# A two-layer graph attention kernel: the last 1024 rows as two groups of 512, close stages, three tiles of layer 2 summed in PSUM

## The diff under test

The last 1024 rows of layer 1 become two groups of 512 rows, each of 8 jobs of 1024 neighbours by 512 rows, with the adjacency for them laid out so on the host. The stages behind a group stand at half slots (two per job), and those of the last two whole-slot groups stand closer (CLOSE). Layer 2's tile 13 and 14 are masked late and, with tile 15, multiplied straight into the six PSUM banks that layer 1 leaves, and are reduced once; the sums of tiles 0 to 12 are weighted ahead of that. Tile 15's compare is shared by ScalarE and VectorE. The check's verdict is formed per partition, and one matmul with ones counts the partitions. Some of the ORs for the check of the entries are put off to the end. The helpers' sizes (rows_of, table, columns, sums and others) follow the group's size; those lines are left out here.

```diff
 IG = 1024
 NB = IG // P
-LB = 4
+TILE = 4096
+LB = TILE // IG
 HALVES = NB // LB
+GROUPS = tuple((b, 8) for b in range(0, 56, 8)) + ((56, 4), (60, 4))
...
-K_SUMS, K_SCALE, K_VALUE, K_EXP, K_X1, K_CENTRE = 1, 2, 3, 4, 5, 5
-K_SQUARE, K_VAR, K_NORM, K_TURN, K_COPY, K_COLS = 6, 6, 7, 8, 9, 9
-K_REF, K_F, K_GF, K_HI, K_LO = 10, 10, 10, 11, 11
+SUMS, SCALE, VALUE, EXPS, X1, SQUARE, NORM, TURN, RECT, MULT, COPY, COLS, FACT, GF, HI, LO = range(16)
+USUAL = (2, 4, 6, 8, 10, 12, 13, 14, 14, 15, 16, 17, 18, 19, 20, 21)
+CLOSE = (2, 3, 4, 4, 5, 6, 6, 6, 8, 8, 8, 9, 10, 10, 10, 11)
+STAGES = (USUAL,) * 6 + (CLOSE,) * 2
+SECOND = tuple((16 * q + 16 + a, 16 * q + 16 + b, 16 * q + 16 + c) for q in range(6)
+               for a, b, c in ((9, 10, 11), (15, 15, 16))) + ((118, 118, 119), (121, 121, None), (127, None, None))
+LAST_TILES = (13, 14, 15)
 K_SROW, K_SROW_COPY = 5, 6
-K_SROW1 = 10
-L_COMPARE, L_ABOVE, L_UNITS = (10, 16), (11, 16), (12, 17)
...
-    NG = JB // NB
-    LOADS = NG * HALVES
-    JOBS = NG * LOADS
-    KEPT = LOADS
-    CHUNKS = 2 * NB
-    BANKS = 6
+    MB, NG = JB // NB, len(GROUPS)
+    KEPT = JB // LB
+    FULL = MB - 1
+    jobs_of = [JB * blocks * P // TILE for _, blocks in GROUPS]
+    first_job = [sum(jobs_of[:g]) for g in range(NG + 1)]
+    JOBS = first_job[NG]
+    banks_of = [-(-2 * blocks // 3) for _, blocks in GROUPS]
+    first_bank = [sum(banks_of[:g]) for g in range(NG + 1)]
+    BANKS = banks_of[0]
+    TILES = JB // LB
+    UNITS = NB * LAST_TILES[0]
...
+        spare = xs[:, NB:NB + 2 * TILE // (4 * F)].rearrange("p n f -> p (n f)").bitcast(U8)
+        part = xs[:, 40:49].rearrange("p n f -> p (n f)")[:, 0:NB * E].rearrange("p (n e) -> p n e", e=E)
+        G8 = xs[:, 49:58].rearrange("p n f -> p (n f)")[:, 0:HB * C2].bitcast(F16).rearrange(
+            "p (n c t e) -> p n c t e", n=HB, c=2, t=2)
...
+        def masks_of(tile):
+            if tile == TILES - 1:
+                return a1[:, (JOBS - 3) % RING], a2[:, (JOBS - 3) % RING]
+            where = spare if tile == LAST_TILES[0] else late
+            return where[:, 0:TILE], where[:, TILE:2 * TILE]
...
+                if g < FULL:
+                    source = adj[g][j // HALVES][j % HALVES]
+                else:
+                    source = adj[FULL][j][g - FULL]
+                pool.dma_start(by_block(load_tile(n), g).bitcast(FP8), source, max_dma_last_dim=RUN).then_inc(semaphore, 16)
...
-                for b in range(LB):
-                    r = nc.scalar.activation(a1[:, s % RING, b], srow_of(0, g), ACT.Relu,
-                                             bias=bigd[0][:, LB * l + b:LB * l + b + 1], scale=BIG)
+                to = by_block(a1[:, s % RING], g)
+                blocks, rows = to.shape[1], to.shape[2]
+                for b in range(blocks):
+                    r = nc.scalar.activation(to[:, b], srow_of(0, g)[:, 0:rows], ACT.Relu,
+                                             bias=bigd[0][:, blocks * l + b:blocks * l + b + 1], scale=BIG)
                 r.then_inc(c_ready, 1)
...
-            def second_compare(q, h):
-                if (q, h) == (0, 0):
+            def second_compare(tile, blocks):
+                if tile == 0:
                     act.wait_ge(a2_ready, KEPT + EARLY)
                     act.wait_ge(srow_ready, srow_count(1, 0))
+                elif tile == TILES - 1:
+                    act.wait_ge(jobs_done, JOBS - 2)
+                elif tile == LAST_TILES[0]:
+                    act.wait_ge(centred, MB + 5)
                 else:
-                    act.wait_ge(unitsL, NB * (2 * q + h))
-                act.wait_ge(cols_copied, NG + q + 1)
-                for b in range(LB):
-                    j = NB * q + LB * h + b
-                    r = nc.scalar.activation(a1L[:, b], srow1[:], ACT.Relu, bias=bigd[1][:, j:j + 1], scale=BIG)
+                    act.wait_ge(unitsL, min(UNITS, NB * tile))
+                act.wait_ge(cols_copied, MB + group_of_tile(tile) + 1)
+                to = by_block(masks_of(tile)[0], 0)
+                for b in blocks:
+                    r = nc.scalar.activation(to[:, b], srow1[:], ACT.Relu, bias=bigd[1][:, LB * tile + b:LB * tile + b + 1],
+                                             scale=BIG)
                 r.then_inc(cL_ready, 1)
...
+            q = NG - 1
+            group_exps(q)
+            square(MB + q)
+            rectify(MB + q)
+            copy_wh(MB + q)
+            factors(MB + q)
+            second_compare(TILES - 1, (0,))
+            high_part(MB + q)
+            second_compare(TILES - 1, (1,))
+            span_exps(1)
             for h in range(2):
                 exps(NG + 1 + h, slice(h * HB, (h + 1) * HB))
-            act.wait_ge(span_ready, 1)
-            nc.scalar.activation(span[:, :, 1], span[:, :, 0], ACT.Exp).then_inc(span_exp, 1)
...
+            def last_products(tile):
+                q = group_of_tile(tile)
+                pe.wait_ge(lo_ready, MB + q + 1)
+                pe.wait_ge(a2L_ready, tile + 1)
+                masks = [by_block(t, 0) for t in masks_of(tile)]
+                for u in range(NB):
+                    for n in range(LB):
+                        for c in range(2):
+                            k = 2 * u + c
+                            first = tile == LAST_TILES[0] and n == 0 and k % 3 == 0
+                            if first:
+                                g = NG - 2 if k // 3 < BANKS - banks_of[NG - 1] else NG - 1
+                                pe.wait_ge(sums_read, first_bank[g + 1])
+                            r = nc.tensor.matmul(chunk(0, k), masks[c][:, n, u * P:(u + 1) * P].bitcast(FP8),
+                                                 table(MB + q)[:, LB * tile + n - GROUPS[q][0], c].rearrange("p t e -> p (t e)"),
+                                                 start=first, stop=False, skip_group_check=True)
+                            if tile == TILES - 1 and n == LB - 1 and (k % 3 == 2 or k == 2 * NB - 1):
+                                r.then_inc(last_banks, 1)
...
+            half_products(JOBS - 1, 0)
+            half_products(JOBS - 1, 1)
+            q = NG - 1
+            last_products(LAST_TILES[0])
+            last_products(LAST_TILES[1])
+            turn(MB + q)
+            multiply(MB + q)
+            sum_nodes(1)
+            last_products(LAST_TILES[2])
+            pe.wait_ge(flags_ready, 1)
+            pe.wait_ge(csum_ready, 2)
+            nc.tensor.matmul(S[1][:, 0:3], ones[:], flags[:], start=True, stop=True).then_inc(counted, 1)
...
+            def second_compare(tile, blocks):
+                dve.wait_ge(jobs_done, JOBS - 2)
+                dve.wait_ge(cols_copied, MB + NG)
+                to = by_block(masks_of(tile)[0], 0)
+                for b in blocks:
+                    j = LB * tile + b
+                    r = ts(to[:, b], srow1[:], negd[1][:, j:j + 1], 255.0, ALU.is_gt, ALU.mult)
+                r.then_inc(cL_dve, 1)
+                dve.wait_ge(cL_dve, 1)
...
+            def judge(layer):
+                f, m, r = fits[:, layer], most[:, layer], ref[:, layer]
+                dve.wait_ge(most_ready, layer + 1)
+                ts(f[:, 1:2], m[:, 0:1], r[:, 1:2], None, ALU.is_ge)
+                ts(f[:, 2:3], m[:, 2:3], r[:, 3:4], None, ALU.is_le)
+                ts(f[:, 3:4], m[:, 1:2], D_TOP, None, ALU.is_le)
+                ts(f[:, 4:5], m[:, 0:1], -D_TOP, None, ALU.is_ge)
+                ts(flags[:, 1 + layer:2 + layer], m[:, 2:3], WH_LEAST, None, ALU.is_ge)
+                dve.wait_ge(span_exp, layer + 1)
+                then(ts(f[:, 0:1], span[:, layer:layer + 1], r[:, 4:5], F1_RANGE, ALU.mult, ALU.is_le))
...
+            def raise_flags():
+                nc.vector.tensor_reduce(flags[:, 0:1], fits[:].rearrange("p l f -> p (l f)"), AX.X,
+                                        ALU.min).then_inc(flags_ready, 1)
+            def decide():
+                dve.wait_ge(counted, 1)
+                then(ts(verdict[:, 0:1], S[1][0:1, 0:1], float(P), None, ALU.is_ge))
+                then(ts(verdict[:, 1:3], S[1][0:1, 1:3], 1.0, None, ALU.is_ge))
+                then(nc.vector.tensor_reduce(verdict[:, 3:4], verdict[:, 0:3], AX.X, ALU.min))
+                nc.vector.tensor_copy(fast_int[0:1], verdict[:, 3:4])
+            def partial_sums():
+                dve.wait_ge(addedL, UNITS)
+                dve.wait_ge(ab_ready, 2)
+                both = sumsL.rearrange("p u c t e -> p (u c) t e")
+                r = both[:, :, 0]
+                then(tts(r, both[:, :, 0], both[:, :, 1], ALU.add))
+                then(tts(r, r, ab[1][:].rearrange("p u c -> p (u c)").unsqueeze(2).broadcast_to([P, 2 * NB, E]), ALU.mult))
+                then(tts(part, sumsL[:, :, 0, 0], sumsL[:, :, 1, 0], ALU.add))
+            def mean_rows():
+                dve.wait_ge(csum_ready, 2)
+                rows = sumsL[:, :, 0, 0]
```

(142 more changed lines are left out.)

544 lines of the change are left out of this document (264 added, 280 removed).

## The program it belongs to

```python
h = relu(layernorm(x))                       # x: 8192 x 64
x = x + gat(h, adj, W0, a0)
h = relu(layernorm(x))
x = x + gat(h, adj, W1.T, a1)

def gat(h, adj, W, a):                       # adj: 8192 x 8192 int32, symmetric, sparse
    Wh = h @ W
    e = leaky_relu((Wh @ a1)[:, None] + (Wh @ a2)[None, :], 0.2)
    attention = softmax(where(adj > 0, e, -9e15), axis=1)
    return elu(attention @ Wh)
```

## The kernel as it stood

| | before |
|---|---|
| time, median of 3 runs | 899.4 us (896.5 to 899.58) |
| the profiled execution's own time | 897.43 us |
| its span, slowest core | 895.6 us (cores: 889.3 to 895.6) |
| DVE busy | 715.9 us, 80% |
| ACT busy | 678.0 us, 76% |
| PE busy | 660.7 us, 74% |
| DMA, moved | 71.05 MB; the adjacency's queue takes 89.9% of the engines' span |
| granted TensorE clock, by core | 0.897 to 0.910 |

### One profiled run, no edit

One profiled execution on the slowest core, in us unless ns is written; L12 is line 12 of the kernel. 1 busy time (PEld: TensorE's weight loads), 2 busy tenths in 40 slices (PEclk: granted clock), 3 DMA queues, 4 the chain that ended last, 5 costly groups with the idle time before them and its releaser, 6 DMA issues.

```text
span 895.6 us, 22211 instructions; the slowest of 8 cores (889.3 to 895.6 us)
## 1 busy us (share of the span) xinstructions
PE 660.7 (74%) x9571; PEld 640.3 (71%) x9571; DVE 715.9 (80%) x977; ACT 678.0 (76%) x746; POOL 97.1 (11%) x154
## 2 busy tenths in 40 slices
PE   1488887959888787868887887867886877767331
PEld 0488887949788787768787877867876867767331
DVE  3589879868987998689977998688976789687646
ACT  1499999987979787888879786879779778774230
POOL 4321000200010000100010000100010000100000
PEclk9999999999999989979999899989899899989566
DMA  9999999999999999999999999999999999990000
GB/s 143 82 86 86 85 87 88 85 86 87 86 87 86 86 86 85 87 86 87 86 87 87 87 82 88 87 87 86 86 87 88 83 88 86 87 82 4 1 0 15
DMA packets 19254, 71.05 MB, mean 79 GB/s; under 512 B 2128, under 2 KB 2512, under 8 KB 19024
## 3 DMA queue, kind: packets, MB, share of 16 engines
q0 software_dynamic: 18432, 67.12, 89.9%
q1 hardware_dynamic: 576, 2.36, 1.0%
q10 hardware_dynamic: 144, 0.10, 0.1%
HBM read 270.63 MB, written 0.26 MB: 302 GB/s over the span
## 4 chain that ended last, share of the span: by engine, by line
DMA 35%; DVE 25%; ACT 16%; issue 15%; PE 8%; POOL 1%; POOLq 0%; DVEq 0%; ACTq 0%; SPq 0%
DMA ring<-adj 33%; ACT a L391 10%; DVE a L767 6%; DVE a L773 6%; PE acc L559 4%; ACT late L405 4%; DVE entries L761 2%; PE S L573 2%; DMA xs<-x 2%; DVE R L805 2%; PE S L535 1%; DVE late L790 1%; DVE late L778 1%; DVE R L825 1%; POOL stats L293 1%
## 5 line engine op out<-in xcount | busy, mean ns | idle before, releaser
L391 ACT ACTIVATE a<-srow,bigd 128x1024 uint8<-128x1024 f32 x512 | 543.8, 1140 | 98.7 <-PE acc L559 98.7
L559 PE MATMUL acc<-G,a 128*128 128x130 f16 x8192 | 542.8, 229 | 40.1 <-DVE a L773 39.2
L559 PEld LDWEIGHTS acc<-G,a 128*128 128x128 fp8e4 x8192 | 523.3, 102 | 45.8 <-DVE a L773 32.4
L767 DVE TENSOR_TENSOR a<-ring,a 128x1024 uint32<-128x1024 uint32 x107 | 130.8, 1222 | 95.2 <-DMA ring<-adj 63.9
L573 PE MATMUL S<-late 128*128 128x130 f16 x1024 | 91.0, 242 | 106.5 <-issue 68.6
L573 PEld LDWEIGHTS S<-late 128*128 128x128 fp8e4 x1024 | 73.6, 108 | 114.3 <-issue 112.9
L773 DVE TENSOR_TENSOR a<-ring,a 128x1024 uint32<-128x1024 uint32 x107 | 130.5, 1220 | 0.0
L761 DVE TENSOR_TENSOR entries<-entries,ring 128x1024 uint32<-128x1024 uint32 x107 | 130.4, 1219 | 0.0
L288 POOL DMA_DIRECT2D ring<-adj x107 | 57.2, 535 | 593.6 <-DVE a L773 587.5
L405 ACT ACTIVATE late<-srow,bigd 128x1024 uint8<-128x1024 f32 x64 | 68.1, 1135 | 12.9 <-PE S L573 12.9
L790 DVE TENSOR_TENSOR late<-late,S 128x260 f32<-128x260 f32 x120 | 48.4, 421 | 12.7 <-PE S L573 12.5
(11 more groups left out here) (131 smaller groups left out, 374.7 us busy)
## 6 DMA issues: line engine op xcount, KB each, us to landing
ring<-adj POOLq DMA_DIRECT2D x107, 512.0 KB, 26.3
kept<-adj POOLq DMA_DIRECT2D x16, 512.0 KB, 60.9
late<-adj POOLq DMA_DIRECT2D x5, 512.0 KB, 94.3
xs<-x SPq DMA_DIRECT2D x1, 1792.0 KB, 15.4
xs<-x SPq DMA_DIRECT2D x1, 256.0 KB, 3.5
out<-ex SPq DMA_DIRECT2D x2, 128.0 KB, 2.2
wp<-weights ACTq DMA_DIRECT2D x1, 98.0 KB, 3.7
```

What stands on the lines that cost most here:

```text
L391: r = nc.scalar.activation(a1[:, s % RING, b], srow_of(0, g), ACT.Relu, bias=bigd[0][:, LB * l + b:LB * l + b + 1], scale=BIG)
L559: r = nc.tensor.matmul(chunk(k), tile[:, s % RING, n, b * P:(b + 1) * P].bitcast(FP8), G0[:, LB * l + n, c].rearrange("p t e -> p (t e)"), ...
L767: tts(u32(a1[:, s % RING]), u32(load_tile(s)), u32(a1[:, s % RING]), ALU.bitwise_and).then_inc(a1_ready, 1)
```

## Expected

Transfers were taken to set the pace up to about 805 us, unchanged; the stretch behind the last masks (816.6 us, perhaps 3 us earlier) shrinks from 79 to 46 us, ending near 859 us. Forecast time 862 us, between 852 and 874 us.

## Measured

New time over old: 0.986, so faster.

| | before | after |
|---|---|---|
| time, median of 4 runs each | 898.33 us | 886.92 us (885.5 to 889.15) |
| ratio, 95% interval | | 0.986 [0.9837, 0.9884] |
| the profiled execution's own time | 897.43 us | 885.5 us |
| spans of the cores, median of 8 | 893.8 us | 879.8 us |
| end of job 113's masks, median of 8 cores | 731.1 us | 731.4 us |

A job's masks end when VectorE's second mask pass of that job does: start plus duration of L773 (L914 after) in the timeline, read on each of the eight cores; each row is a median by itself. The time is 1.4% shorter, beyond the noise but under the 2% from which a change is called faster here, so by that measure it is the same. The stretch behind the last job's masks is 32.8 us shorter; those masks come 18.9 us later. The median of the cores' spans is 14.0 us shorter; the time, which is that of the slowest core, 11.4 us.

The account below looks back on a forecast made before the run.

Parts of the forecast that it names:

- a stretch of 46 us: From the last job's masks to the span's end: 46 us after the change instead of 79, 33 us less.
- the held-back tiles' products: Behind the last masks, before the turning: products of about 5 us each fit beside the last group's sums and normalisation.
- the transfers set the pace: Up to about 805 us, DMA sets one job about every 6.2 us; same bytes, so that part should stay.
- The last masks may come 3 us earlier: At the last job: masks possibly 3 us earlier than 816.6 us, with fewer second-layer products interleaved.
- the strongest way to a kernel that is not faster: Last sixteen slots: close stages stall ScalarE and TensorE over 2 us each, masks 35 us later, 900 us; slower 0.02, same 0.03.
- The term for ScalarE: Last sixteen jobs: a 512-column pass costs 577 ns against 1140 ns for 1024, losing up to 0.5 us per job.
- the 859 us for the span's end: End of the span after the change: near 859 us instead of 895.6, with the time a few us above it.

## Looking back

### Why the prediction was wrong

The main cause of the outcome: the work behind the last job's masks got 32.8 us shorter (79.2 to 46.4 us, median of eight cores), as forecast, but those masks came 18.9 us later (814.4 to 833.3 us), which was not; 11.4 us of the time were left, 898.33 to 886.92 us, where 36 us were forecast. At 1.4% that is less than the 2% from which a change is called faster, to which the prediction gave a chance of 0.95; "the same" had 0.03. Of the 18.7 us that fourteen jobs took longer, the largest part that a run took back is that of the close stages, 7.5 us (102.0 to 94.5 us with these stages placed further apart and all work done); leaving out one of ScalarE's eight compares in each of the last sixteen jobs took back 3.6 us more (90.9), and 7.6 us stayed.

- That behind the last masks a stretch of 46 us would remain instead of 79: right. The trace shows 46.4 us, in the forecast parts: 16.8 us to the turning (16 forecast), 9.4 us to the last tile's products (9.5), 14.5 us to the verdict (14.8), 6.0 us to the end (5.7). No run took the parts of this gain one by one; it rests on the two traces. The core read here is the slowest, hence 46.7 us in all where the median is 46.4.
- That the held-back tiles' products fit beside the last group's sums: right. They end at 849.8 us, 4 us ahead of the turning that they stand before.
- The step that failed: that the transfers set the pace, "so that part should stay" and "The last masks may come 3 us earlier". In the last jobs they did so only while the engines kept up: between the masks of jobs 113 and 127 VectorE waited 10.1 us for loaded tiles before, and for none after. Fourteen jobs from job 113's masks on took 102.0 us instead of 83.3, 18.0 of the 18.7 us in the six jobs in which the stages of the last group of 1024 rows lie. With stages placed in the same half slot as their producers, TensorE waited 6.9 us to turn rows that VectorE and GpSimd were still normalising, with a job's finished masks behind it; ScalarE waited 8.3 us for the projection behind that job's products; VectorE 4.3 us for factors behind ScalarE's next compare. Each wait held up what stood behind it in that engine's order, and so was handed on. TensorE's clock fell besides: in these six jobs the mean granted clock was 0.81 where it had been 0.95, with 0.50 soon behind the wait of 6.9 us, and nearly as many products kept it busy 35.1 instead of 28.1 us. How much of the 18.0 us this made is not shown.
- The prediction named just this as the strongest way to a kernel that is not faster, stalls of over 2 us in each of the last sixteen slots, and gave it no part in the sum. The delay came at 1.3 us a job on average (18.7 / 14), in fact at 3.0 us in each of six jobs and almost none in the other eight. The trace before had told where to look: with these stages further apart, the same three steps waited 1.8, 0 and 0 us.
- The term for ScalarE was mis-sized, and left out of the sum: eight passes over 512 columns cost 4.99 us a job and four over 1024 4.26 us, 0.73 us more where up to 0.5 was forecast. The two durations that the forecast named, 577 and 1140 ns, give 0.06 us a job (the first is that of another pass), and the 859 us for the span's end are 816.6 - 3 + 46 without any such term. Besides, 11 passes of 1024 columns for layer 2 fell in the stretch where 5 had. But this was the smaller cause. With ScalarE's work cut to that of the kernel before (64.1 us busy for the fourteen jobs, 63.7 before) and the stages left close, the jobs still took 96.7 us, 13.4 of the 18.7 us, so ScalarE's added load made 5.3 us. With seven of eight compares and nothing else changed the jobs took 98.9 us.
- A term that the prediction did not name: work that no longer stands behind the last job stands ahead of it. The stages of the first group of 512 rows and the masks of one more tile of layer 2 took VectorE from 67.6 to 75.8 us busy in the fourteen jobs, 8.2 us more. So of the 13.4 us not all are the close stages'.
- The reverse run: with the stages of both groups, from the normalising on, placed half a slot to two slots later and all work done, the jobs took 94.5 us, 7.5 of 18.7 us back, ratio to the kernel before 0.9776 [0.9707, 0.9846]. Spacing the group of 1024 rows alone gained 11.5 us in its own jobs and lost 10.6 us in the next group's.
- Open: with spaced stages and seven of eight compares 7.6 us remain (90.9 against 83.3 us). ScalarE then still waits 8.4 us for the quotients and 7.1 us for the turning. A run that placed the exponentials and all behind them one slot later took the first wait away (0.4 us), but another of 7.7 us came in its place and the jobs took 99.1 us, so that rest is not shown to be those waits. VectorE was idle 16.0 us in the 90.9 us, as in the kernel before (15.7), and busy 7.3 us longer, which would be nearly the whole rest; no run lightened VectorE, so this stays an argument.

The Trainium skill, Perfetto Trace Analysis, section Optimization Strategy, advises, once the engine to optimise for is known, to find the gaps on it within the regime and what blocks it. By busy time that engine is ScalarE in the changed kernel (83.3 us of 104), and its gaps of 20.7 us led to the close stages; taking away its load alone left 13.4 of 18.7 us.

### What to carry to other kernels

Moving a chain's stages closer among engines that run in order was paid here by what stands behind each stage in its engine's order. Before such a move, list for every stage how long its producer in the other engine takes, including the main work that stands between, and keep a slot between them unless nothing waits behind. Where the main stream looks bound by transfers, compare its pace with the engines' slack in that stretch, not over the span, and add to each engine the work that the change brings into it. When a wait is moved, look at the next group of the same stages before counting the gain.

### What the runs showed of the hardware

- A ScalarE compare of 128x512 f32 starts every 0.62 us in a row (8 in 4.99 us), one of 128x1024 every 1.07 us (4 in 4.26 us): a fixed 0.18 us in each, by the difference of the two. The Trainium skill, VectorE: DVE Perf Modes, section on the TRN2 errata, says of VectorE and ScalarE that one large tile pays a fixed cost once and many small ones each time; that half the columns cost more than half the time here (0.62 against 1.07 us) agrees.
- The last tile's 64 products took 6.50 us right after a stretch in which TensorE was busy 2.56 of 9.3 us at a granted clock of 0.50 (1.2 GHz); the same 64 of the tile before, at a granted clock of 1.00 (2.4 GHz), took 3.90 us. The slower tile lies on the path, and the difference is 2.6 us. In the kernel before, the last tile's 64 products took 6.10 us, so slow last products are not new with the change. The window ahead of it, kernel after, core 0 (busy us of PE, PEld, DVE, ACT, POOL, then granted clock, DMA share, GB/s):

```profile
853.90:863.20 9.30, 2.56 (x8) 1.70 (x8) 7.27 (x15) 4.05 (x8) 0.00 (x0) 0.50 0.00 0
```

- GpSimd's power of 128x4 values took 1.04 us beside the jobs and 1.91 us in the last stretch, that of 128x8 1.66 us: half the values did not reliably cost less. The profile's times on GpSimd are rough.
